# Last batch of a 16-batch graph attention: the last row tile's scores in two halves of the heads, and the fifth chunk's transposes first

## The diff under test

All of it acts in the last batch. For tile 3, the 12 matmuls of the first bank run before the 12 of the second, each bank with its own signal; VectorE adds the bias and takes the maximum of each half by itself. The four transposes of chunk 4 stand ahead of the first attention product in TensorE's order instead of behind it. The counters that the other instructions wait for are adapted.

```diff
+            def last_scores(b, slot):
+                t = T - 1
+                pe.wait_ge(s_z, b * T + (t - 1))
+                for half in range(2):
+                    for f in range(FC):
+                        sh, sl = sfh[:, f, t * P:(t + 1) * P], sfl[:, f, t * P:(t + 1) * P]
+                        for i, (s, g) in enumerate(((sh, gh), (sh, gl), (sl, gh))):
+                            mm = nc.tensor.matmul(aff[:, t % 2, half, 0:SH], s, g[:, f, slot, half * SH:(half + 1) * SH],
+                                                  start=(f == 0 and i == 0), stop=(f == FC - 1 and i == 2))
+                    mm.then_inc(s_aff, 1)
+
             def scores(b, slot, pair):
                 pe.wait_ge(s_gl, pair * GU + GU)
-                for t in range(T):
+                for t in range(T if b < B - 1 else T - 1):
...
             def start_sum(b, slot, j):
-                pe.wait_ge(s_z, b * T + (T - 1 if j < 2 else T))
+                pe.wait_ge(s_z, b * T + (T - 1 if j < 2 else T + j - 2))
...
                 scores(b, slot, i)
                 if ahead == 0:
+                    last_scores(b, slot)
                     pe.wait_ge(s_sfq, b * FC + FC)
...
                     last_transposes(b, slot, 3)
+                    last_chunk(b, slot)
                     attend(b, 0)
-                    last_chunk(b, slot)
                     attend(b, 1)
...
             def last_sub_max(b, slot, t):
-                dve.wait_ge(s_mx, b * T + (t + 1))
+                dve.wait_ge(s_mx, b * T + T + 1)
...
+            def last_shift(b, slot, half):
+                t, heads = T - 1, slice(half * D * QG // 2, (half + 1) * D * QG // 2)
+                dve.wait_ge(s_aff, b * T + T + half)
+                dve.wait_ge(s_bx, b * T + T)
+                zt = z[slot][:, t, half * SH:(half + 1) * SH]
+                nc.vector.tensor_tensor(zt, aff[:, t % 2, half, 0:SH], zt, ALU.add).then_inc(s_z, 1)
+                dve.wait_ge(s_z, b * T + T + half)
+                nc.vector.tensor_reduce(mx[:, t, heads], zt.rearrange("p (g m) -> p g m", m=M), AX_X, ALU.max).then_inc(s_mx, 1)
...
                 total(b, slot, 1)
-                shift(b, slot, 3)
                 if ahead == 0:
+                    last_shift(b, slot, 0)
+                    last_shift(b, slot, 1)
                     last_sub_max(b, slot, 3)
...
                     return
+                shift(b, slot, 3)
```

## The computation

```python
def _gat_attention(self_feat, cond_adj, label_bias, Wq, bq, Wk, bk, Wout, bout):
    kv = self_feat[:, :20]
    qh = (self_feat @ Wq.T + bq).reshape(B, N, H, dh)
    kh = (kv @ Wk.T + bk).reshape(B, ng, H, dh)
    aff = jnp.einsum('bnhd,bmhd->bnhm', qh, kh) * (1.0 / np.sqrt(dh))
    aff = jnp.where(mask, aff, NEG) + label_bias[:, :, None, :]
    w = jax.nn.softmax(aff, axis=-1)
    out_t = jnp.einsum('bnhm,bmf->bnhf', w, kv)
    out = jnp.einsum('bnhf,hgf->bnhg', out_t, Wout) + bout.reshape(H, F // H)
    return out.reshape(B, N, F)

output = self_feat + sum(_gat_attention(...) for d in range(2))
return exp_v + jax.nn.relu(output)
```

## Where the time went without the edit

| | |
|---|---|
| time, median of 3 runs | 640.5 us (639.99 to 643.62) |
| the profiled execution's own time | 639.92 us |
| its span in the profile | 638.0 us |
| TensorE matmuls busy | 627.8 us, 98% of the span |
| VectorE busy | 525.8 us, 82% |
| GpSimd busy | 433.2 us, 68% |
| ScalarE busy | 387.7 us, 61% |
| chain that ended last, by engine | PE 85%, DVE 8%, POOL 3%, DMA 2%, ACT 1% |

### Its profile

The page is one execution under the profiler, slowest core; times in us unless marked ns, Lnnn a source line. Parts: engine busy times, 40 slices in busy tenths (PEclk is TensorE's granted clock), DMA queues, the critical chain, the costliest instruction groups (busy, mean ns, idle before and its releaser), DMA issues.

```text
span 638.0 us, 10099 instructions
## 1 busy us (share of the span) xinstructions
PE 627.8 (98%) x3791; PEld 558.8 (88%) x3791; DVE 525.8 (82%) x736; ACT 387.7 (61%) x713; POOL 433.2 (68%) x400
## 2 busy tenths in 40 slices
PE   9999999999999999999999999999999999999996
PEld 6977898889898898989898898989898898989893
DVE  5896899879797888879797888879796888877666
ACT  5556748757485665757485655757485656753342
POOL 0302388875977587975977587966977587966952
PEclk9999999999999999999999999999999999999999
DMA  9975435945757284835856294835856384835161
GB/s 335 412 260 159 146 92 203 214 163 102 277 92 243 60 250 127 211 133 99 285 107 226 65 251 129 227 116 116 268 122 202 73 257 119 224 120 123 46 142 67
DMA packets 54319, 109.51 MB, mean 172 GB/s; under 512 B 27838, under 2 KB 37822, under 8 KB 47422
## 3 DMA queue, kind: packets, MB, share of 16 engines
q1 hardware_dynamic: 52110, 93.13, 44.4%
q0 software_dynamic: 2160, 15.73, 13.8%
HBM read 88.05 MB, written 20.78 MB: 171 GB/s over the span
## 4 chain that ended last, share of the span: by engine, by line
PE 85%; DVE 8%; POOL 3%; DMA 2%; issue 1%; ACT 1%; SPq 0%; DVEq 0%; POOLq 0%; ACTq 0%
PE aff L531 33%; PE aff L511 10%; PE gen L475 8%; PE gen L476 8%; PE gen L477 8%; PE tp L543 4%; PE aff L475 3%; PE aff L477 2%; PE aff L476 2%; PE aff L588 2%; POOL z L1216 1%; PE gen L543 1%; DVE wol L1015 1%; DMA v_scratch<-z 1%; DVE rsum L880 1%
## 5 line engine op out<-in xcount | busy, mean ns | idle before, releaser
L531 PE MATMUL aff<-gh,sfh 128*128 128x320 f32 x512 | 116.8, 309 | 0.6 <-DVE z L944 0.6
L531 PE MATMUL aff<-gh,sfl 128*128 128x320 f32 x512 | 116.7, 309 | 0.0
L531 PE MATMUL aff<-gl,sfh 128*128 128x320 f32 x512 | 116.7, 309 | 0.0
L1216 POOL TENSOR_TENSOR z<-cb,bx 128x640 f32<-128x640 f32 x64 | 98.8, 1585 | 11.0 <-PE tp L477 10.5
L1209 POOL TENSOR_TENSOR xl<-x,xh 128x512 fp32r<-128x512 f32 x62 | 83.2, 1386 | 33.5 <-DVE wkl L1006 24.0
L475 PE MATMUL gen<-xh,w1h 128*128 128x512 f32 x256 | 105.0, 410 | 0.0
L476 PE MATMUL gen<-xl,w1h 128*128 128x512 f32 x256 | 101.2, 395 | 0.0
L477 PE MATMUL gen<-xh,w1l 128*128 128x512 f32 x256 | 101.2, 395 | 0.0
L1213 POOL TENSOR_TENSOR sfl<-sff,sfh 128x512 fp32r<-128x512 f32 x48 | 61.1, 1286 | 57.3 <-ACT sfh L683 57.3
L832 ACT ACTIVATE z<-z 128x640 f32<-128x640 f32 x64 | 47.3, 739 | 81.9 <-POOL z L1228 79.6
L1228 POOL TENSOR_TENSOR z<-z,mx 128x640 f32<-128x640 f32 x63 | 81.5, 1294 | 14.1 <-DVE mx L946 14.0
(11 more groups left out here) (147 smaller groups left out, 1191.7 us busy)
## 6 DMA issues: line engine op xcount, KB each, us to landing
x<-in_x SPq DMA_DIRECT2D x16, 1024.0 KB, 8.8
xn<-in_xn SPq DMA_DIRECT2D x31, 512.0 KB, 5.4
sff<-in_x POOLq DMA_DIRECT2D x15, 1024.0 KB, 8.7
out_y<-sff SPq DMA_DIRECT2D x15, 1024.0 KB, 4.9
msk<-in_mask SPq DMA_DIRECT2D x17, 880.0 KB, 8.0
cb<-c_scratch SPq DMA_DIRECT2D x16, 320.0 KB, 7.0
nz<-nz_scratch SPq DMA_DIRECT2D x16, 256.0 KB, 3.3
wkT<-in_wkT SPq DMA_DIRECT2D x4, 512.0 KB, 8.7
```

Source lines behind the costliest of these rows:

```text
L531: mm = nc.tensor.matmul(aff[:, t % 2, half, 0:SH], s, g[:, f, slot, half * SH:(half + 1) * SH], start=(f == 0 and i == 0), stop=(f == FC - ...
L1216: nc.gpsimd.tensor_tensor(z[slot][:, t, :].rearrange("p (q e) -> p q e", q=QG), cb[:].rearrange("p (q e) -> p q e", q=QG), bx[:, t].rearra ...
```

## Forecast, written ahead of the run

The prediction took VectorE's order to set the pace at the last batch's end: 640.5 us less 0.4 us from the halves, 0.0 from moving the transposes, gives 640.1 us, between 639.1 and 641.2.

## On the chip

The kernel needs nearly the same time, 0.18% less.

The kernel after takes 639.58 us (median of 19 runs, 639.23 to 641.03) against 640.76 us before (19 runs, 639.91 to 643.62): the ratio is 0.9982, with a 95% interval of 0.9975 to 0.999. It is faster by about 1.2 us, less than 1% but more than the measurement's uncertainty.

The account below looks back on a forecast made before the run.

Parts of the forecast that it names:

- The first half could begin earlier by 0.73 us at most: Last batch, tile 3: VectorE, busy until 620.95 us, could begin the first half's addition at most 0.73 us earlier.
- A half pass costs 0.48 us: VectorE, tile 3: a 320-column pass takes about 0.48 us; four with gaps take 2.0 us in place of 1.71 us.
- The way to a slower kernel: VectorE, tile 3: if half passes cost 0.63 us, four take 2.6 us, 0.2 us is lost, time 640.7 us.
- The subtraction still takes 0.83 us: VectorE, tile 3: a 640-column pass takes 0.83 us, and the time saved ahead passes down the chain nearly whole.
- the forecast's 0.42 us: VectorE, tile 3: the four half passes end near 622.97 instead of 623.39 us, so the subtraction starts earlier.
- Moving chunk 4's transposes is worth nothing: TensorE, last batch: moving 0.44 us of transposes ahead of the first attention product is worth 0.0 us, give or take 0.1.
- Sum: 640.5 - 0.4.: Whole kernel: 640.5 us before, less 0.4 us from VectorE's chain, gives 640.1 us, no change by 1%.

## Review

### Why the prediction was right, and what it left out

The forecast was 640.1 us, no change by 1%, from 0.4 us saved in the chain of the last batch. Measured were 639.58 against 640.76 us in one comparison and 639.81 against 640.61 us in another: within 1%, in the direction forecast, and two to three times the 0.4 us.

**The main cause** has two parts. The first is VectorE's shorter chain, and it shows in every profile at the full clock: from the last batch's first score matmul to the last output pass 26.26 us pass in the kernel before, 25.89 us with the halves alone and 25.84 us in the kernel after with TensorE's waits filled by matmuls that change no result. The second is that TensorE's granted clock falls from 2.4 to 1.2 GHz at the end of fewer executions, 4 of 31 instead of 21 of 56 (by their times and mean clocks, a split that luck gives in about 1 case of 40), and each fall costs about 1.5 us: from the wait for chunk 1's low part to the last output pass 6.12 us pass in an execution of the kernel after whose clock fell, and 4.57 us in one of that kernel with the waits filled, whose clock did not. In the comparison for which all clocks are known the mean went from 640.96 to 640.09 us, 0.87 us less; the executions without a fall went from 640.30 to 639.79 us, 0.51 us, and the remaining 0.36 us or so are falls that did not come.

**The first half could begin earlier by 0.73 us at most.** Exceeded: the addition began at 620.81 instead of 621.68 us, 0.87 us earlier, or 0.81 counted from the start of the batch. The bound took VectorE to be busy until the reciprocal ahead had ended; the addition, which does not need its result, began 0.08 us before that end.

**A half pass costs 0.48 us.** Right: 0.43 to 0.49 us, and the four with their gaps take 1.90 us where 2.0 was forecast. The way to a slower kernel, by half passes of 0.63 us, fell with this.

**The subtraction still takes 0.83 us.** Wrong: 1.07 us in all kernels with the halves. It starts 0.68 us earlier by the two profiles, 0.62 counted from the start of the batch, and so now runs beside GpSimd's normalisation of tile 1 (622.04 to 623.10 us), behind which it began before. VectorE's loss of 0.24 us brings 0.62 down to the 0.38 us that reach tile 2's sums. The start gained more than the forecast's 0.42 us and the subtraction lost what the forecast did not have, so that the chain came out at the 0.4 us forecast is partly luck.

The Trainium skill's page GPSIMD Engine Reference, section Specifications, says that GpSimd shares its SBUF interfaces with VectorE and contends with VectorE instructions that have two SBUF inputs. The trace agrees: the subtraction has two such inputs and grew, while the half additions and the maxima beside the same pass, with one SBUF input each, took 0.48 and 0.49 us. (SBUF is the memory on the chip that holds these tiles; the scores lie in another, PSUM.) The kernel before already had such a pair: VectorE's two equal normalisations of tile 3 have two SBUF inputs as well, and the first, beside a GpSimd pass until 626.97 us, took 0.82 us, the second 0.63. (The second overlaps GpSimd's next pass, and there it is GpSimd's that grew, to 0.61 us from a median of 0.44 us over its 64.)

```profile
625.91 1.06 POOL L1240 TENSOR_TENSOR z<-z,rcp 128x512 f32<-128x512 f32 x1
626.43 0.82 DVE L918 TENSOR_TENSOR z<-z,rcp 128x256 f32<-128x256 f32 x1
```

No run moved GpSimd's pass away, so that the pair collides is read from the rows, not tested.

**Moving chunk 4's transposes is worth nothing.** Right: with that move alone the kernel took 640.38 us against 640.67 us, ratio 0.9995 (0.9984 to 1.0007), and its chain was 0.06 us shorter.

**"Sum: 640.5 - 0.4."** The total lies in the range, but this step missed half of the gain or more. It took one profile at a clock of 1.000 for every execution, while the three times before, 639.99, 640.5 and 643.62 us, already spread over 3.6 us. In over a third of the executions before the last attention products seem to run at 1.2 instead of 2.4 GHz: their times and mean clocks say so, and two profiles of the new kernel show such a fall directly. No profiled execution of the old kernel had one. TensorE has two waits ahead of them, 1.07 us until tile 2's weights are normalised and 1.01 us until chunk 1's low part is there, with only short transposes between. With both filled by matmuls that change no result the old kernel's chain stayed at 26.26 us, and its executions lay between 639.37 and 640.08 us instead of 639.85 and 642.66. With the first wait alone filled, none of 12 shows a fall that cost time. The halves shorten this first wait to 0.69 us. The Trainium skill's page TensorE: Matmul & The Clock Gate, section What's actually happening, says that the clock follows how busy TensorE has been lately; the runs agree, since work without use in the wait kept the clock up.

**What stays open.** That the halves, rather than the move of the transposes, make the falls rarer is the likelier reading, because only they shorten the first wait, whose filling was enough. The two runs apart do not settle it: the clock fell in 2 of 12 executions with the halves alone, in 3 of 12 with the move alone. All kernels with the halves together (whole change and halves alone) had 6 of 43, those without (before and move alone) 24 of 68, a split that luck gives in about 1 case of 60. Nor do the halves alone give the whole gain: they took 640.2 us against 640.67 us, 0.47 us less, where the whole change gained 0.8 and 1.2 us; the intervals of the ratios overlap, so whether the move adds something beside the halves is not shown. Nor is it known why the filled kernels' executions are faster than the chain explains: 639.59 us with the clock up, against 640.33 us for those of the old kernel whose clock stayed up, at the same 26.26 us from the last batch's scores on. They carry one tile more, which moves others in memory; this was not tried apart, so it is not shown either that the matmuls alone, without the moved tiles, keep the clock up. And 643.62 us, the longest of the three times before, lies about 1 us above every other execution of that kernel, so one such fall does not explain it.

### What to carry to other kernels

At the end of a kernel, where no other work fills TensorE's waits, a wait can cost twice: its own length, and the half clock of the products behind it. So look at the clock of several executions, not of one profile, and where the times spread by more than the profile explains, try a few matmuls without use in the wait first: here seven of 256 columns, with one small tile more, took away the falls that a third of the executions had, while the shorter chain saved 0.4 us. The mean clock of an execution is not enough for this, since it falls behind the last matmul too, where it costs nothing. When a pass is moved earlier, look also at what runs on GpSimd at its new place; a quarter microsecond of the 0.62 gained was lost there.

### What was not expected of the hardware

- Behind two waits of TensorE of 0.69 and 1.01 us, with 1.2 us of transposes between them, its clock was halved for about 3.4 us (0.50 to 0.51 in the stretches from 629 to 632 us) in the profiled execution. This came in only some executions of one program: by their times and mean clocks in 4 of 31, and in 21 of 56 of the kernel whose first wait is 1.07 us.
- A 640-column subtraction on VectorE took 1.07 us with a GpSimd pass beside it for 0.39 us of its time, and 0.83 us behind that pass; a 256-column normalisation took 0.82 us with one beside it for 0.54 us, and its twin behind that pass 0.63 us.
- The issue of the last four stores took 3.94 us in one execution and 2.19 to 2.21 us in the seven others that were profiled. With its last output pass at 633.46 us, as early as in the earliest of those, that one took 641.23 us where the others of its kernel lie below 640.1 us.
